# Queries stored in two parts and keys in three, and each head loaded in two halves of 64 rows

**Profile.** The page is one execution under the profiler, slowest core; times in us unless marked ns, Lnnn a source line. Parts: engine busy times, 40 slices in busy tenths (PEclk is TensorE's granted clock), DMA queues, the critical chain, the costliest instruction groups (busy, mean ns, idle before and its releaser), DMA issues. The chain is left out here.

```text
span 2354.7 us, 45449 instructions
## 1 busy us (share of the span) xinstructions
PE 2250.2 (96%) x14697; PEld 1690.1 (72%) x14697; DVE 1611.1 (68%) x2927; ACT 1246.5 (53%) x2195; POOL 1173.8 (50%) x706
## 2 busy tenths in 40 slices
PE   7599999789999999999999999789999999999999
PEld 1377777567777777777777777568888888888887
DVE  6467577379999999999999999565444444444443
ACT  2143443478998998898888898432121212212121
POOL 5333334299989999899989998110101010010100
PEclk9799999899999999999999999899999999999999
DMA  6389888999999999999999998332211111111110
GB/s 240 135 311 325 311 321 305 351 402 352 340 348 382 342 341 348 380 337 348 350 369 352 351 338 306 92 120 69 68 63 49 49 40 58 46 52 62 40 36 19
DMA packets 242689, 538.38 MB, mean 229 GB/s; under 512 B 29741, under 2 KB 82989, under 8 KB 242618
## 3 DMA queue, kind: packets, MB, share of 16 engines
q1 hardware_dynamic: 231256, 519.83, 61.2%
q10 hardware_dynamic: 11362, 17.67, 2.2%
HBM read 419.94 MB, written 117.47 MB: 228 GB/s over the span
## 5 line engine op out<-in xcount | busy, mean ns | idle before, releaser
L1001 POOL TENSOR_TENSOR b_bias<-b_bias,b_mask 128x1024 f32<-128x1024 f32 x448 | 946.8, 2163 | 109.0 <-DMA b_mask<-mask_scratch 65.4
L1161 DVE CUSTOM_DVE_ANT_0 b_bias<-b_p_s,b_bias 128x1024 f32<-128x1024 f32 x512 | 620.0, 1211 | 29.4 <-POOL b_bias L1001 17.6
L1099 ACT ACTIVATE b_prob<-b_bias,b_negmax 128x1024 f32<-128x1024 f32 x512 | 588.4, 1149 | 90.5 <-DVE b_negmax L1161 80.3
L1038 PEld LDWEIGHTS b_p_t<-k_ident,b_prob 128*128 128x128 f32 x4096 | 474.9, 141 | 180.4 <-issue 106.1
L1038 PE MATMUL b_p_t<-k_ident,b_prob 128*128 128x128 f32 x4096 | 587.6, 276 | 1.5 <-ACT b_probt L1108 1.3
L1545 ACT ACTIVATE f_act_f<-f_p_h,f_b 128x512 f32<-128x512 f32 x128 | 88.1, 688 | 626.4 <-PE f_p_h L1455 623.9
L1170 DVE COPY b_probt<-b_p_t 128x512 f32<-128x512 f32 x512 | 352.7, 689 | 64.5 <-PE b_p_t L1038 64.4
L1019 PE MATMUL b_p_s<-b_key,b_q 128*128 128x512 f32 x1024 | 365.4, 438 | 21.3 <-DMA b_q<-q_scratch 15.2
L1380 POOL TENSOR_TENSOR f_ht_f<-f_y,f_b 128x512 f32<-128x512 f32 x32 | 41.2, 1287 | 683.9 <-DVE f_y L1573 638.4
L1108 ACT ACTIVATE b_probt<-b_p_t 128x512 f32<-128x512 f32 x512 | 297.6, 581 | 8.1 <-PE b_p_t L1038 8.1
L1052 PE MATMUL b_p_pair<-b_probt,b_val 128*32 128x256 f32 x4096 | 274.3, 386 | 1.1 <-DVE b_ctxn L1185 1.1
(11 more groups left out here) (209 smaller groups left out, 2740.2 us busy)
## 6 DMA issues: line engine op xcount, KB each, us to landing
b_bias<-in_fside_Bx16xSxS SPq DMA_DIRECT2D x512, 512.0 KB, 5.8
b_key<-k_scratch SPq DMA_DIRECT2D x64, 512.0 KB, 6.0
b_q<-q_scratch SPq DMA_DIRECT2D x64, 512.0 KB, 6.9
q_scratch<-a_out_hi SPq DMA_DIRECT2D x64, 256.0 KB, 2.4
q_scratch<-a_out_lo SPq DMA_DIRECT2D x64, 256.0 KB, 2.4
k_scratch<-a_out_hi SPq DMA_DIRECT2D x64, 256.0 KB, 3.5
k_scratch<-a_out_lo SPq DMA_DIRECT2D x64, 256.0 KB, 3.8
c_xin<-in_x SPq DMA_DIRECT2D x4, 2048.0 KB, 13.2
```

The source lines that it names most:

```text
L1001: pool.tensor_tensor(bias[:, buf, :], bias[:, buf, :], mask[:, r, :], ALU.add).then_inc(masked, 1)
L1038: last = pe.transpose(bank[:, c * P:(c + 1) * P], prob[:, j % NPROB, kc * P:(kc + 1) * P], keep["ident"][:, :])
L1099: act.activation(prob[:, j % NPROB, :], bias[:, j % NBIAS, :], ACT.Exp, bias=negmax[:, h % 2, col:col + 1], scale=-1.0, accum_out=total[:, ...
L1161: dve.tensor_tensor_reduce(bias[:, j % NBIAS, :], p_s[j % 2][:, :], bias[:, j % NBIAS, :], -1.0, NO_KEY, ALU.add, ALU.min, negmax[:, h % 2 ...
```

**Starting point.**

| what | before |
|---|---|
| median of three runs | 2355.62 us |
| time of the profiled execution | 2356.48 us |
| its span | 2354.7 us |
| TensorE matmul busy | 2250.2 us (96%) |
| VectorE, ScalarE, GpSimd busy | 1611.1, 1246.5, 1173.8 us |
| mean DMA rate over the span | 229 GB/s |
| read from and written to HBM | 419.94 MB, 117.47 MB |
| granted TensorE clock, mean | 0.983 |

**Computes.**

```python
B, S, D, H = 4, 1024, 512, 16            # 16 heads of 32
x = hidden + strength * response         # a conditioning step of low rank
x = layernorm(x) * (1 + scale) + shift
q = (x @ Wq + bq).reshape(B, S, H, 32).transpose(0, 2, 1, 3)
k = (x @ Wk + bk).reshape(B, S, H, 32).transpose(0, 2, 1, 3)
v = (x @ Wv + bv).reshape(B, S, H, 32).transpose(0, 2, 1, 3)
scores = einsum('bhqd,bhkd->bhqk', q / sqrt(32), k) + attention_bias   # (4, 16, 1024, 1024)
probs = softmax(where(mask, -inf, scores))
x = x + (probs @ v) @ Wo + bo
h = layernorm(x) * g2 + beta2
out = x + gelu2(h @ W1 + b1) @ W2 + b2
```

**Modification.** Queries are stored as high, low and keys as high, low, high. Attention fills the same 128 rows of each buffer with two loads of 64 rows. Both halves of the queries read the whole stored pair (high, low and again high, low); the halves of the keys read rows 0 to 63 (high, low) and rows 32 to 95 (low, high). The four products stand in another order in the sum. The waits count 32 instead of 16 for each head load, and the number of stores to wait for per ring slot follows from the parts.

```diff
-        HIGH_PARTS, LOW_PARTS = ((0, 1), (0, 2)), ((2, 3), (1, 3))
+        HIGH_PARTS, LOW_PARTS = ((0,), (0, 2)), ((1,), (1,))
+        STORED = tuple(16 * len(HIGH_PARTS[r // KC] + LOW_PARTS[r // KC]) for r in range(RING))
...
-                sp.wait_ge(qk_out[i], 64 * NBLK * NQK // RING)
+                sp.wait_ge(qk_out[i], STORED[i] * NBLK)
...
-                        at_least(act, qk_out[r], 64 * (NQK // RING * m + i // RING))
+                        at_least(act, qk_out[r], STORED[r] * m)
...
-                sp.dma_start(key[:, h % 2, :].bitcast(F32), key_h[HG * g + h]).then_inc(key_in[h % 2], 16)
-                sp.dma_start(q[:, h % 2, :].bitcast(F32), q_h[HG * g + h]).then_inc(q_in[h % 2], 16)
+                for half in range(2):
+                    rows = slice(half * 2 * HD, (half + 1) * 2 * HD)
+                    sp.dma_start(key[rows, h % 2, :].bitcast(F32), key_h[HG * g + h][half * HD:(half + 2) * HD]).then_inc(key_in[h % 2], 16)
+                for half in range(2):
+                    rows = slice(half * 2 * HD, (half + 1) * 2 * HD)
+                    sp.dma_start(q[rows, h % 2, :].bitcast(F32), q_h[HG * g + h]).then_inc(q_in[h % 2], 16)
...
-                    pe.wait_ge(q_in[h % 2], 16 * (HG // 2 * g + h // 2 + 1))
-                    pe.wait_ge(key_in[h % 2], 16 * (HG // 2 * g + h // 2 + 1))
+                    pe.wait_ge(q_in[h % 2], 32 * (HG // 2 * g + h // 2 + 1))
+                    pe.wait_ge(key_in[h % 2], 32 * (HG // 2 * g + h // 2 + 1))
...
-        "q": nc.dram_tensor("q_scratch", (B * H, 4, HD, S), F32).ap(),
-        "k": nc.dram_tensor("k_scratch", (B * H, 4, HD, S), F32).ap(),
+        "q": nc.dram_tensor("q_scratch", (B * H, 2, HD, S), F32).ap(),
+        "k": nc.dram_tensor("k_scratch", (B * H, 3, HD, S), F32).ap(),
```

**After the run.** Change in run time: +7.5%.

The changed kernel takes 2530.89 us (median of four runs, 2519.09 to 2547.89) against 2354.68 us (four runs, 2353.28 to 2356.84): a ratio of 1.0753, with a 95% interval of 1.0691 to 1.0815. It is 7.5% slower. The profiled execution took 2547.89 us, its span 2546.1 us; it is the slowest of the four, 17 us above their median.

The account below looks back on a forecast made before the run. The prediction took TensorE to bound the kernel, busy 57.97 of 60 us in the projections and all 400 us in attention. Its terms, -1 + 1 + 0, summed to no change: 2355 us, range 2347 to 2365 us.

Parts of the forecast that it names:

- no DMA work is added, because the bytes are equal: Attention: bytes loaded stay equal; two extra issues per head cost SyncE about 0.8 of roughly 16 us, so 0 us.
- transfers follow compute, since SyncE waits 327.9 of 850 us for a free bias buffer: Attention: TensorE is busy all 400 us and SyncE waits for buffers, so the extra issues fit inside that wait.
- a head load one or two us late would still be in time, with 16 us of lead: Attention: a head load is issued 16 us before first use and lands after 6.9 us, so slight lateness costs nothing.
- the smaller stores are off the path: Projections: TensorE paces, not stores; 25 MB of 67 MB less written only shortens the drain, about -1 us.
- The 1 us expected at the hand-over to attention: End of projections: less store traffic shortens the drain before attention, estimated gain 1 us.
- the first head pays about 1 us: Start of attention: two more load issues ahead of the first score, about 1 us more.
- The strongest way to the other side, slower loads on full engines: Attention: 64-row loads hold DMA engines half longer, about 55 us more, ending at 2410 us; chance of slower 0.23.

**Why the prediction was wrong.**

The main cause of the 7.5%: a load that fills 64 neighbouring partitions moves its bytes at little more than half the rate (packets of 293 ns in place of 159 ns), and attention's DMA engines were already 96% busy. Loads in halves of rows 0 to 63 and 64 to 127, with nothing else of the change, took 2548.11 us (1.0828 times the kernel before); the changed kernel with the same four loads filling every second partition took 2362.08 us (1.0009 times).

- **That no DMA work is added, because the bytes are equal: this step failed.** The forecast set attention's share of the sum to 0 from equal bytes and two more issues per head. But a load's price in engine time is not its bytes: its packets, one row of 4096 bytes each, took 159 ns (median) before, and 293 ns in the 2 us in which the first head's half loads were under way. A head has 256 such packets, so by these two medians, as an estimate, 256 × 159 ns / 16 = 2.5 us on 16 engines become 256 × 293 ns / 16 = 4.7 us, 2.1 us more. The bias loads are slowed beside them: packets above 240 ns are 37% of all of that size in attention, the head loads are only 20% (176 loads of 64 packets out of 57,212), and the rest of that size are bias tiles. Summed over all packets of 52 heads in the middle of attention, a head held the 16 engines for 15.3 of its 16.0 us before and for 19.2 of its 19.1 us after. Of these 3.9 us more, 0.7 us had been free; the 3.2 us that are left match the loss, which was 3.1 us per head there and 190 us over all 64. No run here splits what the other loads lose.
- **That transfers follow compute, since SyncE waits 327.9 of 850 us for a free bias buffer: this hid the limit.** True of the kernel before, and no measure of room. Those waits show that the queue is ahead by some buffers; the DMA share of 0.96 showed how much more work the engines could take, and that was 0.7 us per head. After the change the share is 1.01, the rate 296 instead of 355 GB/s, and TensorE is busy 359 of 400 us.
- **That a head load one or two us late would still be in time, with 16 us of lead: true, but the loads were later than that.** The page's median landing of a query load, 6.9 us before and 12.7 us after, seems to leave room. But TensorE needs both halves. Counted from the first half's issue, three quarters of a pair's landing signals were in after 7.6 us and the last only after 17.9 us (medians, 600 to 1450 us), past the lead. Before, the queries lay ready 9.1 us ahead of their use (median of 62 heads); after, TensorE began a head within 0.5 us of their landing in 55 of 62 heads, and it waited for queries 28 times in 850 us, up to 3.6 us. With the halves in every second partition the last signal was in after 6.0 us. Why a few of the signals come so much later than the others, no run here shows.
- **That the smaller stores are off the path.** Right. With the smaller stores and whole loads of 128 rows the time was 1.0004 times that of before (0.9995 to 1.0014), although the projections' DMA share fell from 0.89 to 0.71. The 1 us expected at the hand-over to attention can't be seen: in the profiled executions the first head load was issued at 447.5 us before and at 450.1 us with the smaller stores.
- **That the first head pays about 1 us.** Mis-sized: the first score started at 457.2 instead of 452.4 us, of which 2.7 us were a later start of the loads (450.1 instead of 447.5 us) and 2.1 us the loads themselves. These are single executions, and no run shows why the start was later.
- **The strongest way to the other side, slower loads on full engines.** That was the mechanism, and it was given with a smaller size: loads 1.5 times as long, 55 us. Measured were packets of 1.8 times the duration (293 / 159), other loads slowed as well, which the term left out, and 190 us.

TensorE's granted clock in attention also fell, between 600 and 1000 us from 1.00 (2.4 GHz) to a mean of 0.94, with short stretches at 1.2 GHz, each begun after the engine had stood idle. The kernels without slowed loads have 1.00 there, so it comes with the waits; with the DMA engines at 1.01 they set the pace, and no run here gives the lower clock a price of its own.

The Trainium skill, page SBUF — State Buffer, section Door 1: The DMA port swizzle, says that partitions 0 to 63 reach 8 of the 16 ports by which DMAs enter SBUF, as do 64 to 127, and gives 196 GB/s for the former against 328 GB/s for 128 partitions at 1 MiB, a ratio of 0.60. The trace agrees: 159 / 293 = 0.54 by packets. The section Can I just issue two DMAs to hit both halves? of that page of the Trainium skill says that two such loads at once gain only 6%. Here the halves were issued one behind the other, and the packets took 293 ns (median) while they were under way. By the port map on that page of the Trainium skill every second partition reaches all ports, and the run with every second partition was fast. That shared ports are the mechanism below the packets' durations is thus the Trainium skill's account; the runs show that the set of partitions decides.

**What to carry to other kernels.**

Count a transfer's price in DMA engine time and not in bytes: where the DMA share is near 1, ask of each changed load which partitions one load fills, and spread a load of fewer than 128 rows over all of them (every second row here) rather than into a block. A queue that waits for free buffers is ahead, but how much more it can take is read from the DMA share. Where a transfer is issued in parts, look at when the last part lands and not at the median of the parts. Saved traffic was worth nothing in a stage that another engine paces: 74 GB/s less in the projections for no time.

**What the runs showed of the hardware.**

- Loads of 64 rows by 4 KB land in 4.3 to 5.0 us (medians) if they fill every second partition, and in 11.9 to 12.7 us in the same stage if they fill a block of 64. The rows' length, their number and the issuing queue are the same.
- Slow loads make the loads beside them slow: the untouched 512 KB bias loads went from 5.8 to 17.8 us to landing, and came back to 5.8 with the other partitions alone.
- The delay isn't even over the 16 landing signals of a load. Of the value loads, which the change doesn't touch (128 rows, 128 KB), 13 signals were in after 3.8 us and the last after 4.8 us before, and after 5.8 and 16.5 us with the half loads beside them (medians, 600 to 1450 us).
- A DMA share at or above 1 doesn't tell how much is moved: at 1.01 attention moved 296 GB/s, and near the start of the same stage, from 458 to 462 us, loads of 128 rows moved 402 GB/s at 1.04.
